# Edge loop of a graph layer: copying gather indices for one set at a time

### What is the reference?

```python
proj = (x @ Wp.T).reshape(-1, H, FO)               # H = 8, FO = 32
scores_src = jnp.sum(proj * a_src, axis=-1)
scores_trg = jnp.sum(proj * a_trg, axis=-1)
s = leaky_relu(scores_src[src] + scores_trg[trg], 0.2)
exp_s = jnp.exp(s - jnp.max(s))
denom = segment_sum(exp_s, trg, N)
attn = exp_s / (denom[trg] + 1e-16)
out = segment_sum(proj[src] * attn[:, :, None], trg, N)
out = elu(out + x @ Wskip.T + bias)
# then: residual, layernorm, top-2 of 8 experts (256 -> 1024 -> 256, gelu), residual
```

### What does the change do?

GpSimd copies four columns instead of eight, once per set instead of once per two sets, into `idx` buffers that rotate with the rows. The copy stands right ahead of the set's gathers, behind the wait for `weigh_done`, and the gathers wait for it through `idx_ready`.

```diff
-        idx, rows = tiles("idx", [P, 2 * SET], I32, n=ROUND // 2), tiles("rows", [P, SET, ROW])
+        idx, rows = tiles("idx", [P, SET], I32), tiles("rows", [P, SET, ROW])
...
                 at = counts(pool, c, 2)
-                one_more = value_of(pool, c + 1)
-
-                def sources(pair):
-                    nc.gpsimd.tensor_copy(idx[pair][:], m["src_tab"][:, bass.ds(ROUND * SET * it + pair * 2 * SET, 2 * SET)]
-                                          ).then_inc(idx_ready[pair], 1)
-
-                sources(0)
                 for u in range(ROUND):
-                    k, pair = u % BUF, u // 2
+                    k = u % BUF
                     pool.wait_ge(begun, 1)
-                    if u % 2 == 0:
-                        pool.wait_ge(idx_ready[pair], one_more)
+                    pool.wait_ge(weigh_done[k], at(u))
+                    nc.gpsimd.tensor_copy(idx[k][:], m["src_tab"][:, bass.ds(ROUND * SET * it + u * SET, SET)]
+                                          ).then_inc(idx_ready[k], 1)
+                    pool.wait_ge(begun, 1)
+                    pool.wait_ge(idx_ready[k], at(u))
                     pool.wait_ge(weigh_done[k], at(u))
                     for i in range(SET):
-                        col = u % 2 * SET + i
                         nc.gpsimd.indirect_dma_start(
                             rows[k][:, i, :], None, table,
-                            bass.IndirectOffsetOnAxis(ap=idx[pair][:, col:col + 1], axis=0)).then_inc(gathered[k], 16)
-                    if u % 2 == 0 and u + 2 < ROUND:
-                        sources(pair + 1)
+                            bass.IndirectOffsetOnAxis(ap=idx[k][:, i:i + 1], axis=0)).then_inc(gathered[k], 16)
```

### What does the profiler show before the change?

The page is one execution under the profiler, slowest core; times in us unless marked ns, Lnnn a source line. Parts: engine busy times, 40 slices in busy tenths (PEclk is TensorE's granted clock), DMA queues, the critical chain, the costliest instruction groups (busy, mean ns, idle before and its releaser), DMA issues. The chain is left out here.

```text
span 3243.0 us, 46157 instructions
## 1 busy us (share of the span) xinstructions
PE 2087.7 (64%) x12432; PEld 1756.9 (54%) x12433; DVE 1939.3 (60%) x5386; ACT 861.2 (27%) x2271; POOL 1817.7 (56%) x2025
## 2 busy tenths in 40 slices
PE   3765666666566666666566666665342899999990
PEld 2444444444445544544444444444241899999990
DVE  6545555655565556555565566555784566656655
ACT  1222111111111111111111111111352454545540
POOL 1007777777777777777777777776275222222110
PEclk7997888888877777777888888888555899999995
DMA  1333333333333333333333333334354322222118
GB/s 44 113 109 99 106 105 105 105 103 106 106 105 105 106 103 106 105 105 106 106 105 103 105 106 106 105 105 98 111 149 116 91 72 68 73 71 69 45 42 237
DMA packets 163652, 326.51 MB, mean 101 GB/s; under 512 B 41487, under 2 KB 95742, under 8 KB 163628
## 3 DMA queue, kind: packets, MB, share of 16 engines
q0 software_dynamic: 98560, 256.53, 29.2%
q1 hardware_dynamic: 45528, 50.33, 5.2%
q10 hardware_dynamic: 19540, 19.40, 1.9%
HBM read 278.03 MB, written 47.99 MB: 101 GB/s over the span
## 5 line engine op out<-in xcount | busy, mean ns | idle before, releaser
L626 POOL DMA_INDIRECT rows<-proj_table,idx x1568 | 1489.4, 950 | 485.3 <-issue 483.7
L670 PE MATMUL banks<-weighed,onehot 128*128 128x264 f32 x3136 | 1104.7, 513 | 773.2 <-DVE weighed L741 773.2
L670 PEld LDWEIGHTS banks<-weighed,onehot 128*128 128x128 f32 x3136 | 753.6, 252 | 954.6 <-issue 800.6
L845 ACT ACTIVATE banks<-score,neg_bound 128x32 f32<-128x32 f32 x392 | 114.1, 291 | 1622.7 <-DVE score L734 1622.7
L731 DVE TENSOR_TENSOR raw_score<-rows,target 128x32 f32<-128x32 f32 x392 | 75.5, 192 | 765.8 <-DMA rows<-proj_table,idx 765.8
L741 DVE TENSOR_TENSOR weighed<-rows,banks 128x1024 f32<-128x1024 f32 x392 | 473.2, 1207 | 0.0
L1441 POOL DMA_INDIRECT results_by_token<-yrow,goes_to x104 | 108.9, 1047 | 479.6 <-DVE yrow L1389 350.7
L1328 ACT ACTIVATE hid<-banks,params 128x256 f32<-128x256 f32 x416 | 198.0, 478 | 268.7 <-PE banks L1284 262.2
L707 DVE TENSOR_TENSOR onehot<-banks,key_tab 128x512 f32<-128x512 f32 x397 | 269.3, 679 | 0.0
L1377 DVE TENSOR_TENSOR hidl<-hid,hidh 128x256 fp32r<-128x256 f32 x416 | 169.7, 424 | 150.2 <-ACT hidh L1322 150.0
L1284 PE MATMUL banks<-f_xth,w1h 128*128 128x256 f32 x832 | 236.3, 284 | 28.7 <-ACT hid L1328 15.3
(11 more groups left out here) (236 smaller groups left out, 3029.9 us busy)
## 6 DMA issues: line engine op xcount, KB each, us to landing
rows<-proj_table,idx POOLq DMA_INDIRECT x1568
w_raw<-in_L_ffn_W_dram POOLq DMA_DIRECT2D x16, 1024.0 KB, 6.5
xrow<-tokens_by_expert SPq DMA_DIRECT2D x106, 128.5 KB, 2.1
c_y<-results_by_token SPq DMA_DIRECT2D x10, 1120.0 KB
proj_table<-trow ACTq DMA_DIRECT2D x50, 128.9 KB
xin<-in_x_dram SPq DMA_DIRECT2D x50, 125.0 KB
skip_rows<-srow ACTq DMA_DIRECT2D x50, 125.0 KB
r_skin<-skip_rows SPq DMA_DIRECT2D x10, 625.0 KB
```

The costliest lines, as they stand in the source:

```text
L626: nc.gpsimd.indirect_dma_start(rows[k][:, i, :], None, table, bass.IndirectOffsetOnAxis(ap=idx[pair][:, col:col + 1], axis=0)).then_inc(ga ...
L670: mm = nc.tensor.matmul(acc_bank[u // 2 % 2][:, 0:ROW], onehot[u][:, i, :], weighed[:, k * SET + i, :], start=(u % 2 == 0 and i == 0), sto ...
L845: nc.scalar.activation(factor[u % 2], score[k][:], ACT.Exp, bias=m["neg_bound"][:]).then_inc(factor_ready[k], 1)
```

### What were the times without the change?

| | |
|---|---|
| time, median of 3 runs | 3242.11 us (3241.94 to 3242.18) |
| the profiled execution's own time | 3244.64 us |
| its span in the trace | 3243.0 us |
| GpSimd gathers in the edge loop (L626) | 1568, 1489.4 us busy, 950 ns mean |
| GpSimd copies of source numbers (L614) | 196, 39.8 us busy, 203 ns mean |
| VectorE busy over the span | 1939.3 us (60%) |
| TensorE busy over the span | 2087.7 us (64%) |

### What was expected?

The prediction took GpSimd's issue of gathers to bound the edge loop. It added 218 us for copies waited for to 3242 us, giving 3460 us, and forecast 3450 us after allowing for the loop's turn, range 3350 to 3490.

### Faster or slower?

New time over old: 1.0739, so slower.

The changed kernel takes 3483.17 us (median of 8 runs, 3480.27 to 3485.12), the kernel before 3242.83 us (median of 8): 240.3 us more, a ratio of 1.0739 (95% interval 1.0728 to 1.0751).

The account below looks back on a forecast made before the run.

Parts of the forecast that it names:

- What bounds the loop: Edge loop: GpSimd's issue of gathers sets the pace; VectorE waits 720 us for rows, GpSimd 0.3 us for a free buffer.
- The sum: Edge loop, copies per round: 0.84 us before, 5.28 us after; 4.44 us more in each of 49 rounds, 218 us.
- three cheap copies: Mid-round copies in the kernel before, where the next gather uses an older copy: 0.06 us each, three a round.
- The allowance for the turn of the loop: Start of a round: part of the 0.77 us may belong to the loop's turn, so a little less than 3460 us.
- the rival built on it: Start of a round: the 0.77 us is nearly all loop turn; copies add at most 12 us, or 3242 us; chance 0.04 (within 0.2%).
- The slack of the other waits: Ahead of each copy: the wait for the weighing should cost nothing, being hardly ever met now while the loop becomes slower.

### Why was the prediction right, and what it left out?

**What bounds the loop.** The prediction held that GpSimd's sequence of gathers sets the pace and that whatever lengthens it lengthens the kernel. That was right: in the edge loop GpSimd's idle time ahead of gathers, its copies and its gathers grew by 238.7 us together, VectorE's wait for rows by 239.2 us, the kernel by 240.3 us.

**The main cause.** A gather that has to wait for a copy made just before it (an at-once wait) stands 0.19 us of copy and 0.77 us of idle time behind the gather ahead of it, where two gathers otherwise stand 0.30 us apart: 0.66 us more. The kernel before had one such place in a round, the changed one has eight. This is shown by moving the copies. With the same eight copies of four columns, each still waited for, but all except a round's first made three gathers earlier, the kernel took 3260.19 us, 15 us over the kernel before. With the four wide copies of the kernel before, each put right ahead of the gathers that wait for it, it took 3350.12 us, 105 us over. Place costs; number and width nearly do not. The waits as such cost nothing that shows: with the wide copies ahead of the odd sets, a round's first gather has five waits that have been met and no copy, and its gap is 0.30 us; in the kernel before, a gather behind a mid-round copy that it does not need has two met waits and a gap of 0.16 us.

The Trainium skill, in "DMA: Bandwidth & Descriptors", section "Anatomy of one DMA — SWDGE (gpsimd) path", says that a DMA engine waits on no semaphore and that the wait stands on the issuing sequencer ahead of the dispatch. The trace agrees in so far as the 0.77 us stand ahead of the gather on GpSimd. Which share of them is the semaphore's way and which the gather's own preparation, no run here separates.

**The sum.** Seven more such waits in each of 49 rounds, less three cheap copies, were put at 218 us. In the trace, 391 of the 392 sets begin with 0.77 us of idle time behind the copy; copies and idle time behind them, less a plain gap of 0.30 us each, grew by 217.7 us. The term was sized right.

**The allowance for the turn of the loop.** The prediction took 10 us off its sum, for 3450 us, in case part of the 0.77 us read at the start of a round belonged to the loop's turn. None does: sets in the middle of a round show the same 0.77 us, and with the wide copies ahead of the odd sets, where a round's first gather has no copy ahead of it, the turn leaves its gap at 0.30 us. That step failed, and so did the rival built on it, in which a copy waited for costs no more than one made ahead.

**The term that was missing.** The 218 us leave 22 us of the measured 240 us. About 19 us of them are eleven more idle times of some 2.05 us, each about 1.75 us over the ordinary gap: fourteen in the changed kernel, three in the one before. They come ahead of every 104th gather of the loop (numbers 113, 217, 321 and so on), where the gather ahead of it came out of an at-once wait. The kernel before has such a wait only in the first set of a round and so meets one in four. With the wide copies waited for ahead of even sets, where these places fall, all fourteen appeared; with the same number of waits ahead of odd sets none did, and the kernel was 19.5 us faster (3330.6 against 3350.12 us). The last 3 us are about the 3.7 us by which the busy time of the gathers themselves grew. The prediction read one round, and that round holds none of the three.

The forecast was thus 33 us short of the measured 3483 us: 22 us by what the sum lacked, 10 us by the allowance, and the rest by rounding. The time still fell into the range because its upper end, 3490 us, stood 30 us above the sum, for no reason that the prediction gives; that it did so is in part luck.

**The slack of the other waits.** The changed kernel also waits, ahead of each copy, until VectorE has weighed the rows of the set four earlier. That this would cost nothing was right: every copy inside the loop starts at the end of the gather ahead of it.

**What stays open.** What happens every 104 gathers is not known. It is counted in gathers: the places are the same with 196 and with 392 copies, and in kernels whose loops differ by over 200 us.

### What carries over to other kernels?

A small copy on the engine that also issues the transfers was nearly free in this kernel (0.06 us) as long as at least one transfer stood between the copy and the wait for it; waited for at once, it cost about ten times that. Price a wait by the one place in the old trace that already has it, then look through the whole loop for rare long gaps, and ask which of them the change will uncover. Prepare an engine's own inputs several transfers ahead rather than one: one gather of lead hid the wait, three hid the rare event too.

### What did the runs show that was not expected?

A gather whose semaphore has long been met issues 0.30 us after the one before, whether it carries waits or not; one whose copy has only just ended needs 0.77 us after the copy, against 0.16 us for a gather that follows a copy it does not need.

An event at every 104th gather cost 1.75 us where the copy stood right ahead of the gathers that wait for it (idle 2.05 us), 1.09 us where one gather stood between copy and wait (idle 1.39 us), and nothing visible with three or more between them. The runs fit an issue that runs ahead of its engine and hides the event unless a wait has just stopped it; that reading is argued from these figures, not shown by itself.

The trace calls the 0.77 us "issue" and names no releaser, except at the loop's first gather, where it names the copy (0.96 us before, 0.95 us after). That the others are waits for the copy too came out of moving the copies, not out of the label.
